# A macaron layer on eight cores: the first three tokens of each convolution unit in batches on GpSimd, the gate as a tanh, SiLU as one activation, new instruction orders

### What is the reference?

```python
def ffn(x, w1, w2, w3):            # w1, w2, w3 quantized to -1, 0, 1
    return _bitlinear(sigmoid(_bitlinear(x, w1)) * _bitlinear(x, w2), w3)

def mixer(h):
    proj = h @ W_in * mup_vector
    z, xBC, dt = split(proj)                       # 512, 768, 64 columns
    xp = pad(xBC, K - 1 zeros in front)            # K = 4 taps
    xBC = silu(conv_b + sum(conv_w[:, k] * xp[:, k:k + L] for k in range(K)))
    dt = softplus(dt + dt_bias); dA = exp(-dt * exp(A_log))
    # scan: state = state * dA + (dt * x) B;  y = state C
    g = (y + D * x) * silu(z)
    return g * rsqrt(mean(g * g) + EPS) * norm_w @ W_out

x = x + 0.5 * ffn(layernorm(x)); x = x + mixer(layernorm(x)); x = x + 0.5 * ffn(layernorm(x))
```

### What was edited?

The three steps on `seam` per plane and the step `k == 0` of each convolution leave VectorE. ScalarE copies the first and last three projection values of each plane into a small tile `edge` (in the space of `g`), and GpSimd computes the first three output tokens of two or three planes at once: one product, two additions, for planes 0 to 2 and for the rest of a unit. The bias moves into the SiLU, which is one ScalarE activation in every unit. The feed-forward's gate is `tanh(x/2) + 1` with the factor 2 taken out at the end; scale factors change accordingly. The orders of all four engines are written anew.

```diff
-DOWN = 0.5 / (XS * HS)
+DOWN = 0.5 / (2.0 * FS)
+EDGE_GROUPS = ((0, 3), (3, CT))
 ORDER "scalar" (before, part of it):
-  ... sig.3.1 sig.3.2 hhi.3.1 csig.0.3 t.1.0 sig.3.3 t.1.1 seg.0.0 dt.1.0 csig.0.4 sig.3.4 ... dts.1.3 ...
 ORDER "scalar" (after, part of it):
+  ... expA ... dts.0.3 ... sig.3.0 sig.3.1 silu.0.0 c.0.4 hhi.3.0 silu.0.1 silu.0.2 hhi.3.1 t.1.0 sig.3.2
+  silu.0.3 t.1.1 sig.3.3 seg.0.0 dt.1.0 hhi.3.2 hhi.3.3 sig.3.4 dts.1.2 dts.1.3 ... sig.3.5 c.1.0 ... silu.0.4
+  ... silu.1.0 ... silu.1.4 dt.3.0 seg.1.0 dts.3.2 dts.3.3 ... decays.16 silu.2.0 ct.2.0 ... silu.3.5 decays.17 ...
 ORDER "gpsimd" (after, part of it):
+  ... hlo.2.3 pow.M.1 edge.0.0 hlo.2.4 hlo.2.5 edge.0.1 ... bmask.0 edge.1.0 dts.1.14 pow.M.3 bmask.1 dts.1.17
+  edge.1.1 ... edge.2.0 bmask.3 edge.2.1 dts.2.14 edge.3.0 dts.2.17 edge.3.1 ...
 act_sig:
-            nc.scalar.activation(dst, src, ACT.Sigmoid, scale=1.0 / XS).then_inc(sig_ready, 1)
+            nc.scalar.activation(dst, src, ACT.Tanh, scale=0.5 / FS).then_inc(sig_ready, 1)
 dve_hid:
-            nc.vector.scalar_tensor_tensor(out=dst, in0=src, scalar=HS, in1=factor,
-                                           op0=ALU.mult, op1=ALU.mult).then_inc(hid_ready, 1)
+            nc.vector.scalar_tensor_tensor(out=dst, in0=factor, scalar=1.0, in1=src,
+                                           op0=ALU.add, op1=ALU.mult).then_inc(hid_ready, 1)
 act_front, kind "c":
-                nc.scalar.activation(dst[:, TAPS - 1:], src[:, TAPS - 1:], ACT.Identity, scale=cw[:, n, TAPS - 1:TAPS],
-                                     bias=cb[:, n:n + 1]).then_inc(cinit_r, 1)
+                if u < OWN:
+                    ends = bass.AP(src, 0, [[UNIT, P], [UNIT - EDGE, 2], [1, EDGE]])
+                    kept = bass.AP(g, (u * CT + n) * 2 * EDGE + EDGE,
+                                   [[Q * P, P], [CT * 2 * EDGE - EDGE, 2], [1, EDGE]])
+                    nc.scalar.activation(kept, ends, ACT.Copy)
+                else:
+                    nc.scalar.activation(edge[:, u, n, EDGE:], src[:, 0:EDGE], ACT.Copy)
+                nc.scalar.activation(dst[:, EDGE:], src[:, EDGE:], ACT.Copy,
+                                     scale=cw[:, n, TAPS - 1:TAPS]).then_inc(cinit_r, 1)
+            elif kind == "ct":
+                ins = nc.scalar.activation(edge[:, OWN, CT - 1, 0:EDGE], src[:, 1:TAPS], ACT.Copy)
-        def act_conv_sig(act, u, n):
-            at = conv_at(u, n)
-            conv_done(act, u, n)
-            if u >= ONE_STEP:
-                nc.scalar.activation(src, src, ACT.Silu).then_inc(silu_a, 1)
-                return
-            if at >= 2:
-                act.wait_ge(silu_l, at - 1)
-            nc.scalar.activation(csig[at % 2], src, ACT.Sigmoid).then_inc(csig_r, 1)
-        def pool_conv_silu(pool, u, n):
-            ...
-            nc.gpsimd.tensor_tensor(dst, dst, csig[at % 2], ALU.mult).then_inc(silu_l, 1)
+        def act_conv_silu(act, u, n):
+            front_read_wait(act, ("c", u, n))
+            act.wait_ge(edge_step, edge_steps(u, [lo <= n < hi for lo, hi in EDGE_GROUPS].index(True)) + 3)
+            src = xc[:, n, :] if u == OWN else xc_light[:, n, :]
+            nc.scalar.activation(src, src, ACT.Silu, bias=cb[:, n:n + 1]).then_inc(silu_a, 1)
+        def pool_edge(pool, u, part):
+            lo, hi = EDGE_GROUPS[part]
+            hi = min(hi, CT if u == OWN else LCT)
+            base = edge_steps(u, part)
+            ...
+            pool.wait_ge(cinit_r, conv_at(u, hi - 1) + 1)
+            windows = bass.AP(g, (u * CT + lo) * 2 * EDGE,
+                              [[Q * P, P], [2 * EDGE, hi - lo], [1, EDGE], [1, TAPS]])
+            products, sums = edge_products[:, lo:hi], edge_sums[:, lo:hi]
+            nc.gpsimd.tensor_tensor(products, windows, cw[:, lo:hi].unsqueeze(2).broadcast_to([P, hi - lo, EDGE, TAPS]),
+                                    ALU.mult).then_inc(edge_step, 1)
+            pool.wait_ge(edge_step, base + 1)
+            nc.gpsimd.tensor_tensor(sums, products[:, :, :, 0:2], products[:, :, :, 2:4], ALU.add).then_inc(edge_step, 1)
+            pool.wait_ge(edge_step, base + 2)
+            dst = (xc if u == OWN else xc_light)[:, lo:hi, 0:EDGE]
+            nc.gpsimd.tensor_tensor(dst, sums[:, :, :, 0], sums[:, :, :, 1], ALU.add).then_inc(edge_step, 1)
 dve_conv:
-            if k == 0:
-                ...
-                nc.vector.scalar_tensor_tensor(out=dst[:, 0:TAPS - 1], in0=src[:, 0:TAPS - 1],
-                                               scalar=cw[:, n, TAPS - 1:TAPS], in1=seam[:, n, :],
-                                               op0=ALU.mult, op1=ALU.add).then_inc(step, 1)
-                return
-            ins = nc.vector.scalar_tensor_tensor(out=dst[:, shift:], in0=src[:, 0:UNIT - shift],
-                                                 scalar=cw[:, n, tap:tap + 1], in1=dst[:, shift:],
+            ins = nc.vector.scalar_tensor_tensor(out=dst[:, EDGE:], in0=src[:, EDGE - shift:UNIT - shift],
+                                                 scalar=cw[:, n, tap:tap + 1], in1=dst[:, EDGE:],
                                                  op0=ALU.mult, op1=ALU.add)
-            if u < OWN:
-                dve_seam(dve, u, n, tap)
-        def dve_tail(dve, u, n):                 # plane CT - 1 of unit 2
-            front_wait(dve, ("ct", u, n))
-            for tap in range(TAPS - 1):
-                dve_seam(dve, u, CT - 1, tap)
```

More of the change, by code:

```diff
@@ L122 @@
[L122 to L126, removed]
@@ new lines @@
+        conv.2.3.3 state.1 dts.2.8 dts.2.9 dts.2.10 dts.2.11 conv.3.0.1 dts.2.12 conv.2.4.1 dts.2.13 conv.2.4.2
+        conv.3.1.1 conv.3.0.2 conv.2.4.3 dts.2.15 conv.3.1.2 conv.3.0.3 dts.2.16 conv.3.3.1 conv.3.2.1
+        conv.3.2.2 conv.3.4.1 conv.3.3.2 conv.3.4.2 conv.3.3.3 conv.3.5.1 conv.3.2.3 conv.3.1.3 conv.3.5.2
+        conv.3.4.3 conv.3.5.3 w.2 xwl.2.0 xwl.2.2 xwl.2.1 xwl.2.3 xdt.0 state.2 g.0 m.0 xdt.1 t2.0 t1.0 s.0 g.1
+        xdt.2 y.0 gate.0 t1.1 m.1 t2.1 g.2 s.1 y.1 t2.2 gate.1 m.2 xdt.3 ms.0 t1.2 g.3 fin.0 ms.1 s.2 y.2 gate.2
@@ L129 @@
+        fin.1 stats.F.4 aggr.F.4 m.3 var.F.4 t1.3 t2.3 ms.2 y.3 gate.3 xlo.4.0 fin.2 stats.F.5 aggr.F.5 xlo.4.1
+        ms.3 var.F.5 fin.3 stats.F.6 aggr.F.6 var.F.6 hid.4.0 hid.4.1 hid.4.2 hid.4.3 xlo.5.0 xlo.5.1 hid.4.4
+        hid.4.5 hid.5.0 hid.5.1 hid.5.2 hid.5.3 hid.5.4 hid.5.5 res.4 res.5
     """),
     "scalar": parsed("""
-        abs.0 abs.1 apply.F.0 abs.2 xhi.0.0 xhi.0.1 sig.0.0 sig.0.1 apply.F.1 hhi.0.0 hhi.0.1 sig.0.2 xhi.1.0
-        sig.0.3 hhi.0.2 xhi.1.1 hhi.0.3 sig.0.4 sig.0.5 wisq hhi.0.4 sig.1.0 hhi.0.5 apply.F.2 sig.1.1 wihi
@@ new lines @@
+        hhi.2.2 c.0.0 c.0.1 dts.0.2 dts.0.3 hhi.2.3 dts.0.4 sig.2.4 dts.0.5 dts.0.6 c.0.2 dts.0.7 hhi.2.4
+        sig.2.5 c.0.3 apply.M.1 hhi.2.5 sig.3.0 sig.3.1 silu.0.0 c.0.4 hhi.3.0 silu.0.1 silu.0.2 hhi.3.1 t.1.0
+        sig.3.2 silu.0.3 t.1.1 sig.3.3 seg.0.0 dt.1.0 hhi.3.2 hhi.3.3 sig.3.4 dts.1.2 dts.1.3 dts.1.4 dts.1.5
+        sig.3.5 c.1.0 hhi.3.4 hhi.3.5 c.1.1 dts.1.6 dts.1.7 silu.0.4 apply.M.2 B.0.0 c.1.2 c.1.3 silu.1.0 c.1.4
+        t.2.0 apply.M.3 t.2.1 t.3.0 t.3.1 silu.1.1 silu.1.2 silu.1.3 silu.1.4 dt.3.0 seg.1.0 dts.3.2 dts.3.3
@@ new lines @@
+        dts.3.4 dts.3.5 dts.3.6 dts.3.7 B.1.0 c.2.0 c.2.1 c.2.2 dt.2.0 dts.2.2 dts.2.3 c.2.3 dts.2.4 dts.2.5
+        dts.2.6 decays.0 decays.1 stack.0 decays.2 c.2.4 decays.3 dts.2.7 c.3.0 c.3.1 decays.4 decays.5 c.3.2
+        decays.6 decays.7 c.3.3 decays.8 decays.9 decays.10 decays.11 decays.12 decays.13 c.3.4 c.3.5 decays.14
+        decays.15 seg.2.0 decays.16 silu.2.0 ct.2.0 silu.2.1 silu.2.2 silu.2.3 silu.2.4 silu.3.0 silu.3.1
+        silu.3.2 silu.3.3 B.2.0 silu.3.4 z.3.0 silu.3.5 decays.17 decays.18 decays.19 btok.0 xb.0 z.3.1 btok.1
@@ L149 @@
+        xb.1 z.3.2 gt.0 sqr.0 btok.2 xb.2 sqr.1 gt.1 btok.3 xb.3 gt.2 z.3.3 sqr.2 apply.F.4 xhi.4.0 sqr.3 gt.3
+        xhi.4.1 apply.F.5 sig.4.0 sig.4.1 hhi.4.0 apply.F.6 sig.4.2 hhi.4.1 sig.4.3 xhi.5.0 hhi.4.2 xhi.5.1
+        hhi.4.3 sig.4.4 sig.4.5 hhi.4.4 hhi.4.5 sig.5.0 sig.5.1 hhi.5.0 sig.5.2 hhi.5.1 hhi.5.2 sig.5.3 sig.5.4
+        hhi.5.3 hhi.5.4 w3last sig.5.5
     """),
     "gpsimd": parsed("""
-        make.0 make.1 make.2 pow.F.0 pow.F.1 wimup hlo.0.0 hlo.0.1 xlo.1.0 hlo.0.2 xlo.1.1 hlo.0.3 pow.F.2 clear
@@ L152 @@
[L152 to L156, removed]
@@ L157 @@
-        silu.1.4 dts.2.1 dts.2.14 decay.1 dts.2.17 decay.2 xw.0 xu.0 sd.0 xu.1 sum.0 xw.1 sd.1 xu.2 sum.1 xw.2
-        sd.2 rs.0 sum.2 rs.1 xu.3 pow.F.4 sum.3 rs.2 pow.F.5 rs.3 hlo.4.0 pow.F.6 hlo.4.1 hlo.4.2 hlo.4.3
-        hlo.4.4 hlo.4.5 hlo.5.0 hlo.5.1 hlo.5.2 hlo.5.3 hlo.5.4
+        make.0 make.1 make.2 make.3 make.4 make.5 pow.F.0 pow.F.1 wimup hlo.0.0 hlo.0.1 hlo.0.2 xlo.1.0 xlo.1.1
+        pow.F.2 hlo.0.3 hlo.0.4 wiscale pow.F.3 hlo.0.5 hlo.1.0 hlo.1.1 hlo.1.2 xlo.2.0 xlo.2.1 pow.M.0 hlo.1.3
@@ new lines @@
```

(23 more changed lines are left out.)

153 lines of the change are left out of this document (57 added, 96 removed).

### What did one profiled run look like?

One profiled execution on the slowest core, in us unless ns is written; L12 is line 12 of the kernel. 1 busy time (PEld: TensorE's weight loads), 2 busy tenths in 40 slices (PEclk: granted clock), 3 DMA queues, 4 the chain that ended last, 5 costly groups with the idle time before them and its releaser, 6 DMA issues.

```text
span 231.8 us, 6105 instructions; the slowest of 8 cores (229.9 to 231.8 us)
## 1 busy us (share of the span) xinstructions
PE 196.0 (85%) x1889; PEld 124.8 (54%) x1889; DVE 176.9 (76%) x417; ACT 177.9 (77%) x356; POOL 142.7 (62%) x167
## 2 busy tenths in 40 slices
PE   0039889999999989889679778789998989799994
PEld 0037346665746545555356333466656747577772
DVE  0188887976599999699988999999675766956432
ACT  0464789999889958889977989989897791857760
POOL 6030799895598878999789400320559968643551
PEclk9999999999999999999999999999999999999999
DMA  5999540000000000000000000000000000000002
GB/s 115 255 272 274 154 62 6 0 3 0 0 3 3 0 0 3 1 3 3 0 1 3 0 0 3 3 0 3 0 0 7 4 3 3 0 3 3 3 4 91
DMA packets 9456, 7.47 MB, mean 32 GB/s; under 512 B 4752, under 2 KB 8528, under 8 KB 9424
## 3 DMA queue, kind: packets, MB, share of 16 engines
q1 hardware_dynamic: 9424, 7.07, 12.2%
HBM read 6.55 MB, written 0.52 MB: 31 GB/s over the span
## 4 chain that ended last, share of the span: by engine, by line
PE 60%; issue 11%; DVE 10%; POOL 6%; ACT 6%; DMA 5%; SPq 0%; DVEq 0%; ACTq 0%; POOLq 0%
PE bank L537 17%; PE bank L571 9%; DMA dec<-w2T_in 5%; PE bank L724 3%; PE bank L1182 3%; PE bank L1081 3%; PE bank L701 3%; PE bank L1219 2%; PE bank L715 2%; POOL shared L675 2%; PE bank L1159 2%; DVE xc_light L1006 2%; PE bank L1149 2%; PE bank L580 2%; PE bank L1196 2%
## 5 line engine op out<-in xcount | busy, mean ns | idle before, releaser
L537 PE MATMUL bank<-shared,w12T 128*128 128x512 f16 x176 | 41.4, 379 | 1.5 <-DVE shared L660 1.4
L1006 DVE SCALAR_TENSOR_TENSOR xc_light<-bank,cw,xc_light 128x509 f32<-128x509 f32 (+2 forms) x45 | 33.5, 745 | 0.5 <-issue 0.2
L675 POOL TENSOR_TENSOR shared<-shared 128x512 f16<-128x512 f32 (+1 forms) x24 | 28.6, 1195 | 4.4 <-ACT shared L669 4.3
L724 PE MATMUL bank<-xnT,wi 128*128 128x512 f16 x126 | 29.8, 379 | 1.7 <-DVE seam L979 1.6
L537 PEld LDWEIGHTS bank<-shared,w12T 128*128 128x128 f16 x176 | 16.8, 98 | 19.3 <-issue 2.4
L571 PE MATMUL bank<-w3T,shared 128*128 128x256 f16 (+1 forms) x192 | 24.0, 272 | 0.2 <-POOL shared L675 0.2
L660 DVE SCALAR_TENSOR_TENSOR shared<-bank,shared 128x512 f32<-128x512 f32 (+1 forms) x24 | 16.4, 684 | 7.9 <-ACT shared L651 5.6
L571 PEld LDWEIGHTS bank<-w3T,shared 128*128 128x128 f16 (+1 forms) x192 | 18.4, 97 | 6.4 <-issue 1.5
L1237 ACT ACTIVATE XB<-xdt 32x128 f32<-32x128 f32 x64 | 19.6, 307 | 2.3 <-PE bank L1182 1.6
L724 PEld LDWEIGHTS bank<-xnT,wi 128*128 128x128 f16 x126 | 11.9, 98 | 14.4 <-issue 3.1
L487 POOL TENSOR_TENSOR rstdF<-vepsF,mhalf 128x4 f32<-128x4 f32 (+2 forms) x7 | 6.2, 886 | 20.3 <-DVE vepsF L478 20.3
(11 more groups left out here) (203 smaller groups left out, 516.2 us busy)
## 6 DMA issues: line engine op xcount, KB each, us to landing
x<-x_in SPq DMA_DIRECT2D x4, 512.0 KB, 13.1
xc<-W_in_in SPq DMA_DIRECT2D x1, 1344.0 KB, 15.4
M<-w1T_in SPq DMA_DIRECT2D x1, 704.0 KB, 6.3
dec<-w2T_in SPq DMA_DIRECT2D x1, 704.0 KB, 11.3
xu<-w3T_in SPq DMA_DIRECT2D x1, 640.0 KB, 11.2
wo<-W_out_in SPq DMA_DIRECT2D x1, 512.0 KB, 5.5
out<-x SPq DMA_DIRECT2D x2, 256.0 KB, 2.2
zs<-mup_in SPq DMA_DIRECT2D x1, 256.0 KB, 12.6
```

The costliest lines, as they stand in the source:

```text
L537: ins = nc.tensor.matmul(dst[0:n, :], w12T[:, k, col:col + n], xsplit[f][j][:, k, 0:pass_tokens(f)], start=(k == 0 and j == 0), stop=(k == ...
L675: nc.gpsimd.tensor_tensor(low, src, high, ALU.subtract).then_inc(hlo_ready, 1)
L724: ins = nc.tensor.matmul(dst[:], wi16[jw][:, k, col:col + P], xnT[:, jx, k, :], start=(i == 0), stop=(i == len(PRODUCTS) - 1))
L1006: ins = nc.vector.scalar_tensor_tensor(out=dst[:, shift:], in0=src[:, 0:UNIT - shift], scalar=cw[:, n, tap:tap + 1], in1=dst[:, shift:], o ...
```

### What were the times without the change?

| | before |
|---|---|
| time, median of 3 runs | 233.46 us (233.38 to 234.19) |
| span of the profiled execution, slowest core | 231.8 us (cores 229.9 to 231.8) |
| PE busy | 196.0 us (85%) |
| DVE busy | 176.9 us (76%), 417 instructions |
| ACT busy | 177.9 us (77%), 356 instructions, among them 14 table loads of 1.28 us |
| POOL busy | 142.7 us (62%), 167 instructions |
| granted clock of PE | 0.996 to 1.000 on all cores |
| chain that ended last | PE 60%, issue 11%, DVE 10%, POOL 6%, ACT 6%, DMA 5% |

### What was expected?

VectorE's chain of waits was taken to bound 85 to 162 us, TensorE the stretches around it. Of 10.3 us removed from VectorE there, 5.3 would count: 233.5 - 5.3 = 228.2 us, range 223.5 to 233.3 us (8 in 10).

### What happened to the run time?

Run time stayed within half a per cent, up by 0.47%.

The changed kernel takes 234.56 us (median of 13 runs, 233.82 to 235.47), the kernel before 233.81 us (13 runs beside them). The ratio is 1.0047, with a 95% interval of 1.0027 to 1.0067: a little slower, where 228.2 us was forecast.

The account below looks back on a forecast made before the run.

Parts of the forecast that it names:

- From 20 to 85 us and from 162 us TensorE sets the time; neither stretch gives much: Early and late stretches: TensorE, nearly always busy, sets the time, so little can be won there.
- The chain of waits between 85 and 162 us runs mostly through VectorE and its issue gaps: 85 to 162 us: VectorE busy 71.9 of 77 us; at most TensorE's 12.2 us idle can be won.
- 69 tiny VectorE instructions, 14.6 us, go: VectorE, whole kernel: removed steps total 14.6 us, about 4.3 before 85 us, 10.3 in the bound stretch.
- Of the 10.3 us between 85 and 162 us about half, 5.3 us, shorten the span: 85 to 162 us: VectorE falls to 61.6 us, but only 5.3 us of the removed time shortens the kernel.
- ScalarE gains 22 copies of up to 0.30 us, saves three to five table loads, and stays where it is: ScalarE: copies add some 5 us, fewer loads save 4 to 6; load stays 67 of 77 us from 85 us.
- The way to the other side: ScalarE's queue: two more loads, a microsecond of waiting, no VectorE gain, about 237 us; slower by over 0.5%: chance 0.13.

### Why was the prediction wrong?

The main cause of the measured outcome is the new order of the first 50 us. The changed kernel ends its first piece of feed-forward, the first residual, at 49.0 us in the mean of its cores, the kernel before at 44.1. With the old order put back up to that point alone, and the changed code and the new orders behind it, the kernel takes 231.60 us, a ratio of 0.9904 (0.9869 to 0.9939) instead of 1.0047. The new start thus costs 3.3 us, more than all the rest of the change wins, 2.2 us (1.0% of the time before). The forecast missed by 6.4 us: 3.3 us are this start, for which its sum had no term, and 3.1 us are the one gain it counted, 5.3 us where 2.2 us came.

Point by point:

- *From 20 to 85 us and from 162 us TensorE sets the time; neither stretch gives much.* This step failed first. It took the start as given, while the diff moved its steps: the filling matmuls ahead of the weight sums, the first threshold ahead of the layer-norm statistics, the third weight sum behind the first projection. On the slowest core the first gated product came at 29.5 instead of 24.9 us. A full TensorE is a property of the old order, not of the stretch. Up to the fourth residual, where the front feed-forward ends, the changed kernel then ran 57.4 instead of 62.5 us. With the old start it ran 60.1, so that 2.7 us of the 5.1 are only the late start being caught up. Of the other 2.4 us about 0.7 are idle time of TensorE that is gone (3.2 to 2.5 us); the rest is matmuls that the new orders put behind this point.
- *The chain of waits between 85 and 162 us runs mostly through VectorE and its issue gaps.* The trace of the kernel before does not bear this out for most of the window. Its chain that ended last, over these 77 us on the slowest core:

```profile
by line: issue 23.2%; PE bank L1081 6.7%; PE bank L537 5.7%; DVE xc_light L1006 5.4%; PE bank L724 5.3%; PE bank L764 4.5%; PE bank L715 3.4%; DVE seam L979 3.2%; POOL shared L675 2.9%; ACT as L1100 2.8%; POOL blk_mask L1433 2.6%; PE bank L
```

  TensorE holds 26.7 us of it, issue time on all engines 17.8, VectorE 15.9, ScalarE 9.0 and GpSimd 6.6. VectorE leads from 107 to 141 us only. The removed steps themselves (L979 and L1000) hold 3.2 us of the chain, less than the 5.3 us that were to come of them.
- *69 tiny VectorE instructions, 14.6 us, go.* They went (417 to 347 instructions), but busy time fell by 9.8 us, 0.14 us for each. The 0.21 us of a row is the length of one instruction, and instructions on this engine overlap. Before the change VectorE showed, in start and length:

```profile
113.32 0.74 DVE L1006 SCALAR_TENSOR_TENSOR xc_light<-bank,cw,xc_light 128x509 f32<-128x509 f32 x1
113.98 0.21 DVE L979 SCALAR_TENSOR_TENSOR seam<-bank,cw,cb 128x3 f32<-128x3 f32 x1
114.11 0.74 DVE L1006 SCALAR_TENSOR_TENSOR xc_light<-bank,cw,xc_light 128x509 f32<-128x509 f32 x1
```

  The tiny step (L979) begins before its forerunner ends and the next begins 0.13 us behind it. Where nothing was waited for, this distance was 0.12 to 0.25 us, most often 0.13 or 0.19. That is its price.
- *Of the 10.3 us between 85 and 162 us about half, 5.3 us, shorten the span.* This is the term that carried the forecast, and it was wrong in size twice over. VectorE's busy time fell by 3.7 us in that window, and by 5.6 us between the same two steps, the third residual and the first matmul on the state. And from the fourth residual to the first matmul on the state, the changed kernel takes 62.4 us where the kernel before takes 62.8; TensorE stands idle there for 8.6 us instead of 9.4. From the fourth residual to the last nothing is won at all, 121.2 us against 120.9. With the changed code in the old orders the stretch to the first matmul on the state does not shrink either: it takes 66.5 us, and 64.7 us after two edge steps and a SiLU were moved to take a wait out. VectorE was busy for most of the stretch, but what ended last there was chains that cross the engines (projection, taps, edge steps, SiLU, transposes; the dt chain; the decay exponentials), and taking a few small steps off one engine did not shorten them.
- *ScalarE gains 22 copies of up to 0.30 us, saves three to five table loads, and stays where it is.* It did better: a copy is 0.17 us long and the next step begins 0.05 to 0.18 us behind its start, and six loads went (14 to 8), so that ScalarE's busy time fell by 5.8 us. The Trainium skill, "ScalarE: Activation LUTs", section "Table sets: the hidden batching unit", has exp and tanh in one set, and the trace agrees: the two loads around the first exponential at 67.1 and 70.2 us are gone.
- *The way to the other side: SiLU waits for the late GpSimd steps on the first three tokens (edge steps), with a table load at every change between silu and tanh.* The end came out on that side, but not by this mechanism in the changed kernel, where loads fell: behind the load for the first SiLU at 83.7 us silu and tanh alternate without a load until an exponential at 93.6 us. The wait was real where the order did not allow for it: with the old orders ScalarE waited 2.3 us for the edge steps of unit 1, TensorE 4.1 us behind it, its clock halved, and the kernel took 237.64 us.

A second loss lies at 154 to 165 us. The new order does the SiLUs of unit 2 behind nearly all decay exponentials, which saves table loads; TensorE idles 3.7 us for them and for a bank, and the clock falls to half on all eight cores (before, on none). Its size is small. Eight filling matmuls held the clock at 1.00 and delayed nothing, and the stretch became 0.4 us shorter on one and the same core than without them, because VectorE was the next to be waited for. (The whole kernel took 234.88 us with them and 231.06 us without, as it lost more behind that place.) What these SiLUs would be worth in a better place was not shown: with the old orders put back behind the state sum of unit 1 the kernel took 246.13 us, with new waits of up to 6.5 us.

The stretch from the first matmul on the state to the last residual is 0.7 us longer in the changed kernel. This goes with the new orders and not with the code, which in the old orders takes 58.0 us there: twelve matmuls have moved into it, and TensorE is busy for 56.6 us instead of 54.5. Not tried was the old code in the new orders, so the 2.2 us that the change wins behind the start are not parted between code and orders.

### What carries over to other kernels?

When a change also rewrites the orders of the engines, compare milestones of the same steps, stretch by stretch and core by core, and check that the same instructions lie ahead of each of them, or compare the idle time of the fullest engine. A gain in the middle and a loss at the start cancel out in the total and in the busy shares. Put the start of a reordered kernel on trial alone, for it is cheap to put back. Price a small VectorE or ScalarE instruction by the distance between two starts in the timeline, not by its mean length. Count as gain at first only what the removed instructions hold of the chain that ended last, here 3.2 of the 11.1 us that they were long between 85 and 162 us.

### What did the runs show of the hardware?

- TensorE's granted clock fell from full to half (2.4 to 1.2 GHz) after or during idle times of 2.4 to 6.5 us in several runs, and of two close together, of 1.4 and 2.3 us in the changed kernel and of 1.4 and 1.6 us with one copy of ScalarE moved. No length of idle time parts the cases: on core 1 of the changed kernel it fell behind a single idle time of 1.8 us at 112 us, while one of 1.9 us at the same step was followed by no fall on any core of the kernel before. Eight matmuls of 512 columns took 3.60 us at full clock and 5.60 across a fall. The Trainium skill, "TensorE: Matmul & The Clock Gate", section "HAM oscillation — how this bites in real kernels", tells of the same: the engine is throttled again in a wait, and the work behind starts cold.
- In the start of the changed kernel eight matmuls took 3.57 us on cores 6 and 7, twice their 1.89 us, where the profile's clock row reads 1.00. The length of the matmuls tells more than that row.
- Filling matmuls held the clock, but were dear. With 34, 18 and 8 of them near 155 us the part behind the first matmul on the state took 61.4, 61.2 and 62.2 us, against 58.8, 58.7 and 58.7 us in the kernels without them. With the eight, TensorE stood still in its row of 512 tiny matmuls with nothing to wait for in the profile, for 2.2 to 3.5 us in two pieces on each core, and on some cores the clock fell there as well; without them no core did so in that row. What holds the engine up at that point was not tested.
- silu and tanh ran on ScalarE without a table load between them; between silu and exp there was a load at every change. A load took 1.28 us.
- A VectorE comparison over 1,536 elements took 1.02 us on all cores of the kernel before and on cores 1 and 5 of the changed kernel. On the six others, where a GpSimd product of 2.34 us ran beside it, it took 2.64 to 2.96 us. That the two engines got in each other's way is my reading of this; no run moved the product alone.
